# Routed feed-forward tiles of 128 rows: first layer with the rows held and the weights streamed, hidden rows turned by TensorE

## The diff under test

Wide tiles are left as they are. In a narrow tile the turned rows become the held operand and the first weights move by 512 columns, two parts of 12 multiplications; the result has the rows on the partitions. ScalarE does one Gelu per part instead of two per quarter; after the second layer of the tile before, TensorE turns the eight 128 x 128 blocks of the hidden rows into banks 4 and 5; ScalarE copies the high part out of there, and VectorE, not GpSimd, makes the low part. In the step of a narrow tile, the turn of the next tile's rows moves from ahead of the second layer to between its two halves. The counts that semaphores are compared with follow from the mixed numbers of parts.

```diff
@@ -315,6 +315,22 @@
 
             return HALVES if ORDER[j] < WIDE else 1
 
+        def is_wide(j):
+
+            return halves(j) == HALVES
+
+        def parts_before(j):
+
+            return sum(KF // 2 if is_wide(i) else 2 for i in range(j))
+
+        def wide_parts_before(j):
+
+            return sum(KF // 2 for i in range(j) if is_wide(i))
+
+        def narrow_parts_before(j):
+
+            return sum(2 for i in range(j) if not is_wide(i))
+
         def uses(j, h):
 
             return sum(1 for i in range(j) if halves(i) > h)
@@ -735,16 +751,18 @@
                 wait_from(pool, sem("layer2_done"), g.n - 1)
                 width = 2 * halves(g.n) * P
                 for q in parts:
-                    pool.wait_ge(sem("gelu"), g.n * (KF // 2) + (q + 1))
+                    pool.wait_ge(sem("gelu"), parts_before(g.n) + q + 1)
                     s = slice(q * width, (q + 1) * width)
                     nc.gpsimd.tensor_tensor(h_lo[g.par][:, s], hf[q][:, 0:width],
                                             h_hi[g.par][:, s].bitcast(F32), ALU.subtract).then_inc(sem("h_split"), 1)
 
             def tile_step(g):
-                split_h(g, range(3))
+                if is_wide(g.n):
+                    split_h(g, range(3))
                 if has_next(g, 2):
                     rstd_rows(g.n + 2)
-                split_h(g, [3])
+                if is_wide(g.n):
+                    split_h(g, [3])
 
 
             pool.wait_ge(sem("b3_in"), 16)
@@ -970,7 +988,7 @@
 
             def high_rows(j):
                 act.wait_ge(sem("m_turned"), j + 1)
-                wait_from(act, sem("layer1_done"), 4 * j)
+                wait_from(act, sem("layer1_done"), parts_before(j))
                 width = halves(j) * D
                 nc.scalar.copy(mT_hi[:, 0:width], bank[0][:, 0:width]).then_inc(sem("m_hi"), 1)
 
@@ -982,13 +1000,13 @@
 
             def high_w1_first(j):
 
-                act.wait_ge(sem("layer1_done"), 4 * j)
+                act.wait_ge(sem("layer1_done"), parts_before(j))
                 high_w1(j, [0])
 
             def split_w2(j, last=False):
 
                 if last:
-                    act.wait_ge(sem("layer1_done"), 4 * TILES)
+                    act.wait_ge(sem("layer1_done"), parts_before(TILES))
                 else:
                     wait_from(act, sem("layer2_done"), j)
                 for q in range(2):
@@ -1002,10 +1020,25 @@
                 wait_from(act, sem("layer2_done"), j - 1)
                 width = 2 * halves(j) * P
                 for q in parts:
-                    act.wait_ge(sem("layer1_done"), j * 4 + (q + 1))
-                    wait_from(act, sem("h_split"), (j - 1) * 4 + (q + 1))
+                    act.wait_ge(sem("layer1_done"), parts_before(j) + q + 1)
+                    if j > 0:
+                        act.wait_ge(sem("h_split"), wide_parts_before(j) - KF // 2 + q + 1)
                     nc.scalar.activation(h_hi[g.par][:, q * width:(q + 1) * width], bank[2 + q][:, 0:width], ACT.Gelu)
                     nc.scalar.activation(hf[q][:, 0:width], bank[2 + q][:, 0:width], ACT.Gelu).then_inc(sem("gelu"), 1)
+
+            def gelu_narrow(g):
+                j = g.n
+                wait_from(act, sem("layer2_done"), j - 1)
+                for c in range(2):
+                    act.wait_ge(sem("layer1_done"), parts_before(j) + c + 1)
+                    act.wait_ge(sem("h_split"), wide_parts_before(j) - KF // 2 + c + 1)
+                    nc.scalar.activation(hf[c][:, :], bank[2 + c][:, :], ACT.Gelu).then_inc(sem("gelu"), 1)
+
+            def high_hidden(g):
+                for c in range(2):
+                    act.wait_ge(sem("h_turned"), narrow_parts_before(g.n) + c + 1)
+                    nc.scalar.copy(h_hi[g.par][:, c * F // 2:(c + 1) * F // 2], bank[4 + c][:, :]).then_inc(
+                        sem("hT_hi"), 1)
 
             def keep_y(g):
                 act.wait_ge(sem("layer2_done"), g.n + 1)
@@ -1017,7 +1050,13 @@
                 if not (isinstance(g.n, int) and g.n == 1):
                     keep_y(g.plus(-2))
                 split_w2(g.n - 1)
-                if has_next(g, 1):
+                if not is_wide(g.n):
+                    gelu_narrow(g)
+                    high_w1_first(g.n + 1)
+                    high_rows(g.n + 1)
+                    high_w1(g.n + 1, [1])
+                    high_hidden(g)
+                elif has_next(g, 1):
                     gelu(g, range(3))
                     high_w1_first(g.n + 1)
                     high_rows(g.n + 1)
@@ -1547,6 +1586,14 @@
                                             msplit[:, lo - HW:lo - HW // 2].bitcast(F32), ALU.subtract).then_inc(
                         sem("w2_split"), 1)
 
+            def low_hidden(g):
+                wait_from(dve, sem("layer2_done"), g.n - 1)
+                for c in range(2):
+                    dve.wait_ge(sem("hT_hi"), narrow_parts_before(g.n) + c + 1)
+                    f = slice(c * F // 2, (c + 1) * F // 2)
+                    nc.vector.tensor_tensor(h_lo[g.par][:, f], bank[4 + c][:, :], h_hi[g.par][:, f].bitcast(F32),
+                                            ALU.subtract).then_inc(sem("hT_split"), 1)
+
             def tile_step(g):
                 low_w2(g.n - 1, parts=[0])
                 if has_next(g, 1):
@@ -1556,6 +1603,8 @@
                     prepare(g.n + 1)
                 if has_next(g, 2):
                     rows_stats(g.n + 2)
+                if not is_wide(g.n):
+                    low_hidden(g)
 
 
             def second_rows():
@@ -1859,11 +1908,20 @@
 
             def layer1(j):
                 pe.wait_ge(sem("m_split"), j + 1)
+                if is_wide(j):
+                    layer1_wide(j)
+                else:
+                    layer1_narrow(j)
+
+            def layer1_wide(j):
                 width = halves(j) * P
                 for q in range(KF // 2):
                     if q % 2 == 0:
                         pe.wait_ge(sem("w1_split"), j * 2 + q // 2 + 1)
-                    wait_from(pe, sem("gelu"), (j - 1) * 4 + (q + 1))
+                    if j > 0 and (is_wide(j - 1) or q < 2):
+                        pe.wait_ge(sem("gelu"), parts_before(j - 1) + q + 1)
+                    elif j > 0:
+                        pe.wait_ge(sem("hT_split"), narrow_parts_before(j - 1) + q - 1)
                     for m in (2 * q, 2 * q + 1):
                         f = slice(m * P, (m + 1) * P)
                         to = bank[2 + q][:, (m % 2) * width:(m % 2 + 1) * width]
@@ -1873,16 +1931,39 @@
                                                  (mT_hi[:, s], mT_lo[:, s]), k == 0, k == KD - 1)
                     last.then_inc(sem("layer1_done"), 1)
 
-            def layer2(g):
+            def layer1_narrow(j):
+                for c in range(2):
+                    pe.wait_ge(sem("w1_split"), j * 2 + c + 1)
+                    pe.wait_ge(sem("gelu"), parts_before(j - 1) + c + 1)
+                    f = slice(c * F // 2, (c + 1) * F // 2)
+                    for k in range(KD):
+                        s = slice(k * P, (k + 1) * P)
+                        last = split_product(nc.tensor, bank[2 + c][:, :], (mT_hi[:, s], mT_lo[:, s]),
+                                             (m1h[:, k, f], m1l[:, k, f]), k == 0, k == KD - 1)
+                    last.then_inc(sem("layer1_done"), 1)
+
+            def turn_hidden(j):
+                for c in range(2):
+                    pe.wait_ge(sem("gelu"), parts_before(j) + c + 1)
+                    for i in range(KF // 2):
+                        last = nc.tensor.transpose(bank[4 + c][:, i * P:(i + 1) * P], hf[c][:, i * P:(i + 1) * P],
+                                                   ident[:, :])
+                    last.then_inc(sem("h_turned"), 1)
+
+            def layer2(g, between=None):
                 j = g.n
                 m2h, m2l = m2[j == TILES - 1]
                 wait_from(pe, sem("y_ready"), j)
                 for h in range(halves(j)):
+                    if h == 1 and between is not None:
+                        between()
                     for m in range(KF):
                         if h == 0 and m % (KF // 2) == 0:
                             pe.wait_ge(sem("w2_split"), j * 2 + m // (KF // 2) + 1)
-                        if h == 0 and m % 2 == 0:
-                            pe.wait_ge(sem("h_split"), j * 4 + (m // 2 + 1))
+                        if is_wide(j) and h == 0 and m % 2 == 0:
+                            pe.wait_ge(sem("h_split"), wide_parts_before(j) + m // 2 + 1)
+                        if not is_wide(j) and m % (KF // 2) == 0:
+                            pe.wait_ge(sem("hT_split"), narrow_parts_before(j) + m // (KF // 2) + 1)
                         at = m * halves(j) * P + h * P
                         s = slice(at, at + P)
                         last = split_product(nc.tensor, bank[1][:, h * D:(h + 1) * D],
@@ -1892,9 +1973,14 @@
 
```

(13 more changed lines are left out.)

## The program it belongs to

```python
def _L1_ffn_ref(x, expert_weights, expert_indices, w1, w2):
    ...
    for e in range(NUM_EXPERTS):          # w1[e]: 256 x 1024, w2[e]: 1024 x 256
        h = jax.nn.gelu(xg @ w1[e], approximate=False)
        y = jnp.where((bin_ids == e)[:, None], h @ w2[e], y)
    ...
    out = jnp.zeros((T, hs), x.dtype).at[token_ids].add(w * y)
```

## The kernel as it stood

| | |
|---|---|
| median of 3 runs | 1106.18 us (1105.97 to 1108.09) |
| profiled execution, its own time | 1108.57 us |
| span of its trace | 1106.8 us |
| TensorE busy | 1073.8 us (97%) |
| VectorE busy | 876.4 us (79%) |
| ScalarE busy | 556.7 us (50%) |
| GpSimd busy | 620.3 us (56%) |
| granted TensorE clock, mean | 0.992 |

### Its profile

How to read it: one execution, slowest core, us unless ns; L and a number is a source line. 1 busy time by engine, 2 the same in 40 slices (tenths; PEclk the granted TensorE clock), 3 DMA queues, 4 the chain that set the end, 5 groups by cost and what they waited for, 6 DMA issues and landing times.

```text
span 1106.8 us, 27266 instructions
## 1 busy us (share of the span) xinstructions
PE 1073.8 (97%) x6943; PEld 952.0 (86%) x6943; DVE 876.4 (79%) x2588; ACT 556.7 (50%) x1573; POOL 620.3 (56%) x951
## 2 busy tenths in 40 slices
PE   7899998999999989999999999999999999999997
PEld 5667776888888879999999988888888888888886
DVE  4897778888888865887777776888888888888883
ACT  4666663443444367777787663343343433334332
POOL 3564332666666655677776753555555555555432
PEclk9999999999999999999999999999999999999997
DMA  6767764212221326767767721222222222222100
GB/s 179 229 201 225 228 204 136 61 63 73 74 77 57 108 76 216 236 222 236 249 222 249 231 91 44 64 67 73 69 71 69 69 81 63 64 83 62 50 22 22
DMA packets 134536, 136.04 MB, mean 123 GB/s; under 512 B 16492, under 2 KB 120392, under 8 KB 134472
## 3 DMA queue, kind: packets, MB, share of 16 engines
q1 hardware_dynamic: 125624, 126.06, 36.2%
q0 software_dynamic: 3072, 8.39, 2.2%
q10 hardware_dynamic: 5776, 0.83, 0.5%
HBM read 97.10 MB, written 38.14 MB: 122 GB/s over the span
## 4 chain that ended last, share of the span: by engine, by line
PE 73%; DVE 11%; POOL 6%; issue 5%; ACT 2%; DMA 2%; POOLq 0%; SPq 0%; DVEq 0%; ACTq 0%
PE bank L88 19%; PE bank L90 19%; PE bank L89 19%; PE bank L1792 8%; POOL rstd L361 3%; DVE msplit L1538 2%; PE bank L1807 2%; DVE stats L348 1%; PE bank L1737 1%; PE bank L1748 1%; DVE msplit L1545 1%; DMA wraw<-in_L_ffn_w_dram 1%; POOL veps L358 1%; DVE mxn L368 1%; DVE xn L368 1%
## 5 line engine op out<-in xcount | busy, mean ns | idle before, releaser
L88 PE MATMUL bank<-wsplit,xT_lo 128*128 128x512 f32 x512 | 207.9, 406 | 0.9 <-ACT my L1014 0.9
L89 PE MATMUL bank<-wsplit,xT_hi 128*128 128x512 f32 x512 | 202.4, 395 | 0.0
L90 PE MATMUL bank<-wsplit,xT_hi 128*128 128x512 f32 x512 | 202.3, 395 | 0.0
L1435 DVE SCALAR_TENSOR_TENSOR even<-bank,gw,even 128x256 f32<-128x256 f32 x320 | 153.1, 479 | 28.6 <-PE bank L90 26.1
L657 POOL TENSOR_TENSOR aT_lo<-aT,aT_hi 128x256 fp32r<-128x256 f32 x126 | 94.2, 747 | 137.1 <-ACT aT L921 136.1
L740 POOL TENSOR_TENSOR h_lo<-hf,h_hi 128x512 fp32r<-128x512 f32 (+1 forms) x92 | 140.6, 1552 | 20.9 <-ACT hf L1008 20.6
L916 ACT CAST aT_hi<-bank 128x256 fp32r<-128x256 f32 x190 | 71.2, 375 | 128.0 <-PE bank L1792 125.9
L90 PEld LDWEIGHTS bank<-wsplit,xT_hi 128*128 128x128 f32 x512 | 96.1, 188 | 23.0
L88 PE MATMUL bank<-gnn_hi,aT_lo 128*128 128x256 f32 x384 | 109.2, 284 | 0.9 <-DVE aT_lo L1376 0.9
L88 PE MATMUL bank<-mT,msplit 128*128 128x256 f32 (+1 forms) x368 | 103.7, 282 | 5.8 <-issue 3.5
L90 PE MATMUL bank<-gnn_hi,aT_hi 128*128 128x256 f32 x384 | 108.8, 283 | 0.0
(11 more groups left out here) (218 smaller groups left out, 3220.2 us busy)
## 6 DMA issues: line engine op xcount, KB each, us to landing
wraw<-in_L_ffn_w_dram SPq DMA_DIRECT2D x92, 512.0 KB, 4.7
kept<-st SPq DMA_DIRECT2D x64, 192.0 KB, 2.0
xa<-in_x_dram SPq DMA_DIRECT2D x64, 128.0 KB, 2.2
vin<-kept SPq DMA_DIRECT2D x64, 128.0 KB, 2.1
xin<-in_x_dram SPq DMA_DIRECT2D x64, 128.0 KB, 2.2
out_dram<-xo SPq DMA_DIRECT2D x64, 128.0 KB
routed_x<-zeros SPq DMA_DIRECT2D x22, 256.0 KB, 2.3
adjin<-in_adj_dram SPq DMA_DIRECT2D x64, 64.0 KB, 2.0
```

What stands on the lines that cost most here:

```text
L88: pe.matmul(out, lhs_lo, rhs_hi, start=first, stop=False)
L89: pe.matmul(out, lhs_hi, rhs_lo, start=False, stop=False)
L90: return pe.matmul(out, lhs_hi, rhs_hi, start=False, stop=last)
L1435: nc.vector.scalar_tensor_tensor(out=dst[:, :], in0=bank[EXPERT_BANK[c]][:, h * D:(h + 1) * D], scalar=gw[g.par][:, e:e + 1], in1=start[:, ...
```

## Expected

Routed stage taken as bound by TensorE's issue, VectorE close behind. Narrow step 11.8 us against 11.5, plus 0.1 us for ScalarE's copies: 7 x 0.4 = 3 us slower, likeliest 1108.8 us, range 1102.5 to 1113.

## On the chip

Change in run time: +0.31%.

| | kernel before | changed kernel |
|---|---|---|
| median | 1106.08 us (8 runs, 1105.55 to 1108.27) | 1109.80 us (8 runs, 1108.12 to 1111.61) |
| ratio to before | | 1.0031, 95% interval 1.0023 to 1.0040 |
| span of the trace | 1106.8 us | 1106.4 us |
| routed stage: start of the first to start of the last first layer | 398.93 to 639.21: 240.28 us | 396.74 to 642.50: 245.76 us |

The changed kernel is slower by 0.31%, 3.7 us in the medians. The two spans do not show it, and must not be set against each other: the profiled execution of before took 1108.57 us, longer than any of its eight timed runs, that of the changed kernel 1108.12, the fastest of its own. The trace of before starts the routed stage 2.2 us later and has a granted clock of 0.93 from 1000 us to its end, both far from the change. The stage itself is compared here, by the starts of TensorE's first layers.

The account below looks back on a forecast made before the run.

Parts of the forecast that it names:

- TensorE's saving: Narrow first layer: 48 multiplications of 128 columns, 5.32 us, become twelve of 512, 2.8 us; 2.5 us less per tile.
- The wait that takes it back: Second layer in the narrow step: TensorE waits 0.2 us, then after four slices another 1.5 to 2.0 us.
- second step: VectorE makes the second low half of the second weights only from 524.88, behind both normalizations, to 526.1 or 526.6 us.
- The turns of the hidden rows: Eight transposes added on TensorE in each narrow tile: 0.9 us, by the 0.115 us spacing of such turns.
- The narrow step: Step of a narrow tile, its terms added up: 11.8 us against 11.5 before.
- The mis-sized term: Two new copies on ScalarE push the following weight casts by about 1 us, priced at 0.1 us more.
- The sum: Seven narrow tiles times 0.4 us: the kernel 3 us slower.
- GpSimd as slack: GpSimd's splits in narrow tiles vanish; they were taken as slack.
- The other side: VectorE, without GpSimd's splits beside it, delivers the second half about 1.5 us earlier; most gain stands: 1098 us; faster 0.25.

## Looking back

### Why the prediction was right

The changed kernel took 3.7 us more (1109.80 against 1106.08 us); 2.7 more had been forecast, with slower as the likeliest side.

The routed stage repeats three steps: a narrow one, in which TensorE does the first layer of a tile of 128 slots, the step behind it, and a wide one as the third. The main cause: in the narrow step TensorE was busy all the time before, but the work it was given came just in time, from VectorE. Shortening the narrow first layer from 5.3 to 2.75 us only brings TensorE earlier to work that is not ready. It waits 0.3 us for the first low half of the second weights and 1.5 us for the second, which VectorE makes behind two row normalizations; the eight turns of hidden rows add 0.8 us. So the narrow step saves nothing: it takes 11.66 us where it took 11.52. What makes the kernel slower lies mostly in the step behind, which takes 9.54 us where it took 9.07, for the most part because the two new copies on ScalarE delay that engine's queue; the third loses 0.1 us. With the copies cut to a quarter of their columns the kernel timed as before, ratio 1.0002 (0.9983 to 1.0022), where the changed kernel has 1.0031 (1.0023 to 1.0040).

Point by point:

- **TensorE's saving.** Twelve multiplications of 512 columns were put at 2.8 us and took 2.75; 2.5 us less per tile is right.
- **The wait that takes it back.** Forecast 0.2 and 1.7 us, measured 0.34 and 1.49 us between the starts of the multiplications, of which the trace books 0.19 and 1.27 as idle. With VectorE's order turned round in the changed kernel the wait was gone and the narrow step fell to 10.26 us. With half of the narrow first layer simply left out of the kernel before, and nothing added, the kernel did not gain: 1113.3 us against 1107.8. In six of its narrow steps a wait of 2.1 us or more was followed by a granted clock of 0.5, which cost some 1.5 us each time; without that the step would be 0.4 us shorter than before, for 2.7 us of work left out. So most of the saving cannot be had while VectorE's order stands, and the prediction's reading that TensorE's issue bounds the kernel, from 11.50 busy of 11.50 us, did not hold by itself; its second step, which looked at when VectorE delivers, was the one that counted.
- **The turns of the hidden rows.** Forecast 0.9 us on the path, measured 0.8; turning them twice made the narrow step 0.87 us longer, and the ratio to before 1.0070 instead of 1.0031.
- **The narrow step.** Forecast 11.8 us, measured 11.66 in five of seven. The first came out at 10.47 us, without the second wait; one took 13.52 us. In that one the first wait was 2.07 us, and a granted clock of 0.50 (1.2 GHz) followed.
- **The mis-sized term.** "I price at 0.1 us more" for what ScalarE's copies do further on was too little. Measured, the two steps behind a narrow one lose 0.5 + 0.1 us, 3.8 us over the stage where 0.7 were priced. ScalarE's copies (1.08 us for the pair) push its casts and Gelus back, GpSimd's splits follow the Gelus, and one of them is then running when VectorE wants to split the next first weights, which takes 1.69 us instead of 1.23; TensorE waits for what VectorE makes after it. With the copies cut to a quarter of their columns, that step fell from 9.54 to 9.16 us and the split to 1.39; this shows that the copies carry most of the loss, 0.38 of 0.47 us. That GpSimd's splits are the link is read from the traces alone. The 0.1 us of the third step was not taken apart.
- **The sum.** Seven times 0.4 us gave 3 us; by the trace it is about 0.75 us in a full period of three steps, and the stage is 5.5 us longer: 1.7 in the narrow steps, 2.8 in the steps behind them, 1.1 in the wide ones. The 1.7 are the one step with the low clock (1.9 us more) and the first narrow step (1.1 us less) beside 0.14 us in each but the first; without the low clock the seven narrow steps would be 0.2 us shorter than before, where 2.1 us more were forecast. So it is in part luck that the total came within 1 us of the forecast: three quarters of the forecast loss lay in the narrow steps, and the measured loss lies in the steps behind them. The medians say 3.7 us, and 5.5 less 1.9 would fit them, but that the low stretch is missing in most executions is not shown: the rest of the kernel, outside the stage, takes 866.5 us in the trace of before and 860.6 in that of the changed kernel, so single traces do not settle a difference of 2 us.
- **GpSimd as slack.** "I take them as slack" for its narrow splits was wrong by about half a microsecond in each narrow step, in the change's favour. Before, these splits ran beside VectorE's second half of the weights (GpSimd busy from 523.53 to 528.91 us), which took 1.75 us; with GpSimd idle it took 1.21, as it does elsewhere alone. It ended 5.97 us into the step instead of 6.49, and since TensorE started on it at once (ready at 526.73, used at 526.78), the 1.5 us wait would else have been 2.0 us. That GpSimd is the reason is read from the traces; no run tested it. The forecast's sum had 1.7 us for the wait, between the two.
- **The other side.** The strongest case for a gain was that VectorE would by itself deliver the second half about 1.5 us earlier. It came 0.5 us earlier: VectorE started on it 4.76 us into the step, where it had been 4.74, and only its duration fell. When VectorE was made to do it ahead of the normalizations, the narrow step did fall by 1.4 us, but the kernel stayed 0.18% slower than before, not 8 us faster: the step behind grew from 9.54 to 10.0 us and more. By the traces, ScalarE's first two weight casts in that step then waited 0.35 to 0.73 and 0.25 to 0.74 us for the loads of raw weights in all seven periods, and not at all in the changed kernel. The price of 1098 us given for this case was far too low: it took away one wait and left out the next one and the copies on ScalarE. No run had both the turned-round order and short copies, so how much of the saving could be kept is open.

### What to carry to other kernels

An engine that is busy 100% of a step is not proof that less work for it shortens the step: look when its next inputs are finished, and subtract. Here the normalized rows came 0.5 us ahead of their turn and the second half of the weights 0.7 us ahead of its use, so little more than that could be won. Of 2.5 us less work nothing was kept in the step. And a wait taken away must be followed into the next step or two, on every engine that the change also gives work; 1.1 us of copies on ScalarE, busy 8.57 of 9.07 us in the step behind, cost most of half a microsecond there. An engine that is off the path can count too: VectorE's subtraction took 1.75 us while GpSimd was at work and 1.21 while it was idle.

### What the runs showed of the hardware

The granted clock fell after some of TensorE's waits and not after others of the same length. Where it fell in a narrow step it stood at 0.5 (1.2 GHz) for some 3 to 3.5 us, at a cost of 1.5 to 1.9 us. With half of the narrow first layer left out, all six waits of 2.1 to 2.6 us were followed by it. Of six waits of 1.99 to 2.13 us in the run with the turn ahead of the second layer two were followed by it and four were not. A single wait of 2.07 us in the changed kernel was, and one of 2.09 us in the changed kernel with VectorE's order turned round was not. With the other order in the kernel before, one of six waits of 0.77 us was; none of the 1.26 to 1.28 us waits of the changed kernel was. At the stage's start every one of the eight traces has a wait of 1.94 to 1.98 us that was not followed by it, and 10 us later one of 3.5 us that was. "HAM oscillation — how this bites in real kernels" of the Trainium skill's page "TensorE: Matmul & The Clock Gate" says that waits between bursts of multiplications can bring the throttle back and that the next burst then starts slow; the traces agree for the waits after which the clock fell, at 1.5 to 1.9 us each. What decides whether it comes is open.

VectorE's subtraction of two 128x1024 SBUF operands took 1.21 to 1.23 us alone and up to 2.31 us beside GpSimd's subtractions. Whichever started second seemed to wait for the other (VectorE 1.69 us with 0.5 us of GpSimd's left, GpSimd 2.30 us when it came second, where its subtraction of 128x512 takes 1.29 alone); that is a reading of a few rows, and no run tested it. The Trainium skill's "GPSIMD Engine Reference", in its Specifications, says that GpSimd's SBUF interfaces are shared with VectorE, with contention when VectorE's instruction has two SBUF inputs; these rows agree.
